# Values of two key blocks in one go on TensorE, a third exponential slot, and stack transfers four at a time

## The edit

TensorE takes two key blocks per `pv` step: it waits until the exponentials of the second block are written, then multiplies both blocks, 8 matmuls without anything in between; the count that frees slots still goes up after each block. `PT` gets a third slot. The planner gives such a step 250 ns and the columns of both blocks. The transfers of a stack go over four lanes, each with a count of its own: a transfer is issued when the one before it on its lane has landed, so at most four are under way. The planner's cost of a stack goes from 27000 to 28000 ns. To make room for the third slot, `attnT` takes the place of `xn`, and two waits say so.

```diff
-W_BANKS, ST_BANKS, PT_SLOTS = 3, 3, 2
+W_BANKS, ST_BANKS, PT_SLOTS = 3, 3, 3
+LANES = 4
...
+            if old >= 0:
+                prev = prev + [("dve", ("wo", old, 3))]
...
-            job("sp", ("stack", k, ot), 27000, at(0.2) if ot == 0 else at(0.7),
+            job("sp", ("stack", k, ot), 28000, at(0.2) if ot == 0 else at(0.7),
...
-            for v, (half, kb) in enumerate(PVS):
+            for v in range(1, NPV, 2):
+                half, kb = PVS[v]
...
+                cost = 250 + sum(4 * (BANK - max(j - 4 * half, 0) * P) / 2.4 for j in (kb - 1, kb))
...
-                job("pe", ("pv", k, g, v), mm(cols, 4) + 60, due, [("act", ("exp", k, g, PV_LAST[v]))] + free
+                job("pe", ("pv", k, g, v), cost, due, [("act", ("exp", k, g, PV_LAST[v]))] + free
...
-        attnT = sb("attnT", [P, 2, KC, 2 * P])
+        attnT = xn[:, :, :, :].rearrange("p i n (c t) -> p i (n c t)", c=KC).rearrange("p i (c t) -> p i c t", c=KC)
...
+                        turn = lane[n % LANES]
+                        if k or ot or n >= LANES:
+                            sp.wait_ge(*turn.upto(k, 3 * ot + n // LANES))
                         sp.dma_start(stack[term * DH:(term + 1) * DH, ot * HC * T:(ot + 1) * HC * T],
-                                     parts[:, which[term], kind, :]).then_inc(stacked[ot].sem, 16)
+                                     parts[:, which[term], kind, :]).then_inc(turn.sem, 16)
+                        n += 1
...
                 if c == 4:
-                    act.wait_ge(*stacked[0].upto(k, 12))
+                    for turn in lane:
+                        act.wait_ge(*turn.upto(k, 3))
...
+                    if k >= 2:
+                        dve.wait_ge(*full(("wo", k - 2, i + 2)))
...
-            def weighted_values(k, g, v):
-                half, kb = PVS[v]
-                pe.wait_ge(*exp_done.upto(k, g * NEX + PV_LAST[v] + 1))
-                if kb == 0:
+            def weighted_values(k, g, last):
+                half = PVS[last][0]
+                pe.wait_ge(*exp_done.upto(k, g * NEX + PV_LAST[last] + 1))
+                if PVS[last][1] == 1:
...
+                for v in (last - 1, last):
+                    kb = PVS[v][1]
+                    slot = ((k * NG + g) * NPV + v) % PT_SLOTS
+                    cols = BANK - max(kb - 4 * half, 0) * P
+                    for j in range(GH):
+                        h = g * GH + j
+                        mm = pe.matmul(O[32 * j:32 * j + VA, (half + 1) * BANK - cols:(half + 1) * BANK], Vaug[:, kb, h * VA:(h + 1) * VA],
+                                       PT[:, slot, j, 0:cols], start=(kb == 0), stop=(kb == 4 * half + 3), tile_position=(0, 32 * j))
+                    mm.then_inc(pv_done.sem, 1)
```

More of the change, by code:

```diff
@@ L224, in plan @@
                     o = (k * NG + g) * NPV + v - PT_SLOTS
-                    free = [("pe", ("pv", o // NPV // NG, o // NPV % NG, o % NPV))] if o >= 0 else []
+                    free = [("pe", ("pv", o // NPV // NG, o // NPV % NG, o % NPV | 1))] if o >= 0 else []
                 job("act", ("exp", k, g, u), ac(n * w), due, [("pe", ("st", k, g, u))] + free)
-            for v, (half, kb) in enumerate(PVS):
+            for v in range(1, NPV, 2):
+                half, kb = PVS[v]
                 due = gs + tg * PV_LAST[v] / NEX - 500
-                cols = BANK - max(kb - 4 * half, 0) * P
+                cost = 250 + sum(4 * (BANK - max(j - 4 * half, 0) * P) / 2.4 for j in (kb - 1, kb))
                 free = []
-                if kb == 0 and m + half >= 2:
+                if kb == 1 and m + half >= 2:
                     o = m + half - 2
                     free = [("act", ("ocopy", o // 2 // NG, o // 2 % NG, o % 2))]
-                job("pe", ("pv", k, g, v), mm(cols, 4) + 60, due, [("act", ("exp", k, g, PV_LAST[v]))] + free
-                    + ([("dve", ("v", k, i)) for i in range(4)] if g == 0 and v == 0 else []), PE_LAG)
+                job("pe", ("pv", k, g, v), cost, due, [("act", ("exp", k, g, PV_LAST[v]))] + free
+                    + ([("dve", ("v", k, i)) for i in range(4)] if g == 0 and v == 1 else []), PE_LAG)
             for t in range(2):
@@ L434, in build @@
         part1, rest1, part2, part3 = (Signal(sem(n), NW) for n in ("part1", "rest1", "part2", "part3"))
-        stacked = [Signal(sem(f"stacked{o}"), 12, step=16) for o in range(KC)]
+        lane = [Signal(sem(f"stack_lane{i}"), 6, step=16) for i in range(LANES)]
         moe_logits = Signal(sem("moe_logits"))
@@ L497, in send_stack @@
                     sp.wait_ge(*st_full.upto(k - 1, (2 * ot + 2) * NEX))
+                n = 0
                 for term in range(len(Q_PARTS)):
                     for stack, kind, which in ((QS, 0, Q_PARTS), (KS, 1, K_PARTS)):
+                        turn = lane[n % LANES]
+                        if k or ot or n >= LANES:
+                            sp.wait_ge(*turn.upto(k, 3 * ot + n // LANES))
                         sp.dma_start(stack[term * DH:(term + 1) * DH, ot * HC * T:(ot + 1) * HC * T],
-                                     parts[:, which[term], kind, :]).then_inc(stacked[ot].sem, 16)
+                                     parts[:, which[term], kind, :]).then_inc(turn.sem, 16)
+                        n += 1
             def store(k, h):
@@ L629, in first_part @@
                 if c == 4:
-                    act.wait_ge(*stacked[0].upto(k, 12))
+                    for turn in lane:
+                        act.wait_ge(*turn.upto(k, 3))
                 if c == 0 and k:
-                    act.wait_ge(*stacked[1].upto(k - 1, 12))
+                    for turn in lane:
+                        act.wait_ge(*turn.upto(k, 0))
                 act.activation(parts[:, 0, kind, hf * BANK:(hf + 1) * BANK], proj[:, c % 2, :], ACT.Copy).then_inc(part1.sem, 1)
@@ L1079, in max_unit @@
                 if i == 0:
-                    pe.wait_ge(*stacked[g // 2].upto(k, 12))
+                    for turn in lane:
+                        pe.wait_ge(*turn.upto(k, 3 * (g // 2) + 3))
                 for q in range(n):
@@ L1121, in weighted_values @@
                         pe.wait_ge(o_zero, 1)
-                if g == 0 and v == 0:
+                if g == 0 and last == 1:
                     pe.wait_ge(*empty(("v", k, 3)))
[L1124 to L1130, removed]
+                for v in (last - 1, last):
[7 more added lines that the diff above has]
+                    mm.then_inc(pv_done.sem, 1)
             def turn_outputs(k, g, t):
```

## The program it belongs to

```python
# layer 0: biases, rotary positions, masked scores
scores = jnp.einsum('bhqd,bhkd->bhqk', Q, K) / scale
scores = jnp.where(causal, scores, jnp.float32(-jnp.inf))
out = jnp.einsum('bhqk,bhkd->bhqd', jax.nn.softmax(scores, axis=-1), V)
# layer 1: scores * mask (masked scores count as 0), softmax of scores / T ** 0.5
```

## Baseline

| | |
|---|---|
| median of 3 runs | 1730.38 us (1730.19 to 1731.06) |
| the profiled execution's own time | 1736.93 us |
| its span, first to last instruction | 1735.2 us |
| TensorE busy | 1551.3 us, 89% |
| VectorE, ScalarE, GpSimd busy | 69%, 46%, 14% |
| mean granted TensorE clock | 0.947 of full speed |

### Its profile

The page is one execution under the profiler, slowest core; times in us unless marked ns, Lnnn a source line. Parts: engine busy times, 40 slices in busy tenths (PEclk is TensorE's granted clock), DMA queues, the critical chain, the costliest instruction groups (busy, mean ns, idle before and its releaser), DMA issues.

```text
span 1735.2 us, 26902 instructions
## 1 busy us (share of the span) xinstructions
PE 1551.3 (89%) x10398; PEld 807.8 (47%) x10398; DVE 1204.3 (69%) x2674; ACT 803.8 (46%) x1548; POOL 238.6 (14%) x196
## 2 busy tenths in 40 slices
PE   2787995999999999997959989899999998999998
PEld 1444443464445544463424644445444564446444
DVE  7864873767776777778747678676677677776871
ACT  1112443446555555634434456244555554553655
POOL 5221201102021211112011002010211121021000
PEclk9888897999999989998989999899999999999998
DMA  4336033042063206070230341502406150607000
GB/s 165 39 35 74 2 37 38 1 52 24 10 66 45 31 2 74 11 113 1 33 42 1 45 79 15 60 1 30 45 2 74 19 57 2 74 2 98 2 2 25
DMA packets 44095, 66.28 MB, mean 38 GB/s; under 512 B 7328, under 2 KB 18880, under 8 KB 43968
## 3 DMA queue, kind: packets, MB, share of 16 engines
q1 hardware_dynamic: 40800, 63.77, 28.9%
q10 hardware_dynamic: 3168, 0.79, 0.3%
HBM read 9.23 MB, written 4.19 MB: 8 GB/s over the span
## 4 chain that ended last, share of the span: by engine, by line
PE 75%; DVE 13%; DMA 6%; ACT 3%; issue 2%; SPq 1%; POOL 0%; DVEq 0%; ACTq 0%; POOLq 0%
PE WB L984 22%; PE O L1128 16%; PE WB L1083 14%; PE ST L1108 14%; DMA QS<-nmT 5%; PE ST L1111 3%; PE WB L1086 3%; DVE mxa L915 3%; ACT PT L673 2%; DVE rope_b L805 2%; PE WB L1136 1%; DVE mxb L915 1%; PE WB L1009 1%; PE WB L1050 1%; DVE WB L808 1%
## 5 line engine op out<-in xcount | busy, mean ns | idle before, releaser
L673 ACT ACTIVATE PT<-ST 128x512 f32<-128x512 f32 (+1 forms) x1216 | 626.1, 577 | 595.3 <-PE ST L1111 460.1
L915 DVE TENSOR_REDUCE mxa<-WB 128x1 f32<-128x512 f32 (+3 forms) x864 | 537.5, 664 | 161.6 <-PE WB L1086 94.5
L1108 PE MATMUL ST<-QS,KS 99*128 99x512 bf16 (+3 forms) x1536 | 436.3, 337 | 68.0 <-DMA QS<-nmT 53.4
L1083 PE MATMUL WB<-KS,QS 96*128 96x512 bf16 (+3 forms) x1536 | 454.8, 339 | 17.3 <-DVE proj L809 5.6
L1128 PE MATMUL O<-PT,Vaug 128*17 128x512 f32 (+3 forms) x3072 | 323.6, 497 | 5.6 <-ACT PT L673 3.3
L1108 PEld LDWEIGHTS ST<-QS,KS 99*128 99x128 bf16 x1536 | 149.6, 100 | 256.3 <-ACT PT L673 102.2
L1083 PEld LDWEIGHTS WB<-KS,QS 96*128 96x128 bf16 x1536 | 148.9, 100 | 251.4 <-DVE mxa L915 77.6
L915 DVE TENSOR_REDUCE mxb<-WB 128x1 f32<-128x384 f32 (+3 forms) x352 | 210.3, 635 | 24.1 <-PE WB L1086 22.4
L1086 PE MATMUL WB<-negmask,identb 128*128 128x128 bf16 x1024 | 204.4, 226 | 0.0
L1111 PE MATMUL ST<-negmaskT,identb 128*128 128x128 bf16 x1024 | 201.3, 225 | 0.0
L572 POOL TENSOR_TENSOR proj<-proj,parts 128x512 f32<-128x512 f32 x64 | 73.9, 1160 | 597.8 <-ACT parts L633 597.6
(11 more groups left out here) (140 smaller groups left out, 1402.9 us busy)
## 6 DMA issues: line engine op xcount, KB each, us to landing
QS<-parts SPq DMA_DIRECT2D x96, 256.0 KB, 13.7
KS<-parts SPq DMA_DIRECT2D x96, 256.0 KB, 15.2
x<-in_x SPq DMA_DIRECT2D x4, 1024.0 KB, 5.5
out<-x SPq DMA_DIRECT2D x8, 512.0 KB, 13.5
QS<-nmT ACTq DMA_DIRECT2D x32, 24.0 KB
w_q<-in_w_q SPq DMA_DIRECT2D x2, 256.0 KB, 6.2
w_k<-in_w_k SPq DMA_DIRECT2D x2, 256.0 KB, 6.1
cos<-in_cos SPq DMA_DIRECT2D x1, 512.0 KB, 5.4
```

Of the source, the lines that this page charges most:

```text
L673: act.activation(PT[:, q % PT_SLOTS, j:j + n, 0:wd], src, ACT.Exp, scale=float(SCALE[STAGES[k][1]])).then_inc(exp_done.sem, 1)
L915: dve.tensor_reduce(dst, bank, AX.X, ALU.max).then_inc(emptied, 1)
L1083: mm = pe.matmul(bank[:, q * wd:(q + 1) * wd], QS[0:KR, h + qb * P:h + (qb + 1) * P], KS[0:KR, h + seg * BANK:h + seg * BANK + wd], start= ...
L1108: mm = pe.matmul(ST[:, o + i * wd:o + (i + 1) * wd], KS[0:KM, h + kb * P:h + (kb + 1) * P], QS[0:KM, h + q0:h + q0 + wd], start=True, stop ...
```

## Measured

Change in run time: -1.7%.

The changed kernel takes 1700.35 us (1698.31 to 1706.47) where the kernel before takes 1730.29 on the same chip; the ratio is 0.9832 [0.9807, 0.9858]. That is 29 us, 1.7%, faster. The forecast was 1682 us: the time lies in its range, 1654 to 1712, but outside the 1670 to 1694 that the forecast proper was given. The profiled execution of after takes 1698.31 us, 38.6 less than that of before, which stood 6.5 above its median.

A forecast was written before the change was run, and what follows sets the result against it. TensorE's own work was taken to set the pace, apart from its waits for the maxima's transfer. Pairs -30, waits for exponentials +3 and lanes -21 sum to -48 us, giving 1682 us against 1730.38; range 1654 to 1712.

The forecast's parts named there:

- The switches: Value steps on TensorE: pairing removes 177 groups at 0.195 us each, 34.5 us of TensorE time.
- The lanes: Sends of the maxima meeting a stack: with at most four transfers ahead they take 10.9 us; -21 us, bounds 0 and -53.
- The rival by which a send waits for the whole stack whatever is under way: Stack transfers: sends wait for the stack's end despite lanes, so lanes gain nothing; 1703 us, chance 0.15.
- a send queues behind what was issued before it: Sends of the maxima during stacks: each waits for transfers issued earlier, 2.34 us apiece, plus 2.67 us of its own.
- The pairs' value at the end: Value steps in pairs: -30 us from saved switches and +3 us for waits on exponentials.
- What part comes out at the end?: Saved TensorE time: 0.87 of 34.5 us shortens the run, -30 us, between -27.6 and -34.5.
- The waits for exponentials: Pairs on TensorE wait for the second block's exponentials: +3 us, bounds 0 and 65 us.
- The slower rival: Pairs wait for exponentials, +65 us of idle time on TensorE, and all gain is lost; 1744 us, chance 0.08.
- the lanes do nothing for the sends: Sends wait for the stack's end, or by turns just as long, whatever is under way; 1703 us, chance 0.15.
- saved TensorE time turns into waits: Half of the 34.5 us saved on TensorE is lost waiting for VectorE or ScalarE; 1695 us, chance 0.15.
- The new order: The planner's new costs shift the order of all work; counted as 0 with +-12 us.
- ScalarE's waits for stacks: ScalarE waiting for stack landings (`KS<-parts`): left at 3.7 us in 3 waits; long waits were a sign of error.

The follow-up runs named there:

- e1: Kernel before with the four lanes alone, its order, two slots and single value steps untouched; ratio 0.9872 to the kernel before.
- e2: Kernel before with pairs and three slots but no lanes, in its old order, each pair at its second block's place; ratio 1.0195 to the kernel before.
- e3: Changed kernel (pairs and four lanes) in the order of the kernel before, each pair at its second block's place; ratio 1.0002 to the kernel before.
- e4: Changed kernel in its own order with all twelve stack transfers issued at once (twelve lanes); ratio 1.004 to the kernel before.
- e6: Changed kernel with two lanes in place of four, same order; ratio 0.9711 to the kernel before.
- e5: Changed kernel with single value steps instead of pairs, order planned anew at 250 ns plus columns each, four lanes and third slot kept; ratio 0.9757.
- e11: Changed kernel with single value steps, planned at 250 ns plus columns each, and two lanes instead of four; 1666.86 us, ratio 0.9621 to the kernel before.
- e12: Changed kernel with its pairs planned at the old price of two single steps; ratio 0.9766 to the kernel before.
- e8: Pairs and four lanes in the order of the kernel before, with 131 pairs split by the step that followed them; ratio 1.0057 to the kernel before.
- e9: Changed kernel with a fourth slot, order planned with it, two start-up loads left out so results are not the reference's; ratio 0.9804.

## Looking back

### Why the prediction was right and wrong

**The switches: right.** 177 groups fewer at 0.195 us were to save 34.5 us. The count fell from 369 to 192, and the sum of the switches from 72.0 to 37.7, by 34.3. TensorE's busy time fell by only 18.2 all the same, while the small gaps grew by 17.2 (81.2 to 98.4).

**The lanes: right, in size and in the main in cause.** The estimate of 10.9 us for a send behind four lanes stands against 9.3 to 11.2 in the chain. Waits fell to 28.8 us (forecast: about 30), the longest to 6.7 (some 8). The term was -21, and e1 gives -22; with pairs the lanes are worth more, 33 us from e2 to e3 and 36 from e4 to the changed kernel. The stack lands after 29.5 us, as forecast. The rival by which a send waits for the whole stack whatever is under way is ruled out by e1, e4 and e6: up to 22.2 us behind twelve, some 10 behind four, 4.5 to 6.2 behind two.

By the Trainium skill, DMA: Bandwidth & Descriptors, "Queues, rings and completion order", the DMA engines take turns between queues packet by packet, and a send would not stand behind all that the other queue holds. The totals of the three runs disagree: the wait goes with the transfers under way. But the packets of the trace show both. These are the queues' rows of the kernel before from the issue of the send at 255.16 us to its first packet (255.16 to 266.38), and from there to 276 us; q1 is SyncE's queue, q10 ScalarE's.

```profile
q1 hardware_dynamic: 700, 1.27, 107.7%
```

```profile
q1 hardware_dynamic: 501, 0.90, 89.1%
q10 hardware_dynamic: 99, 0.02, 3.1%
```

For 11.2 us the send moved nothing while 700 packets of the stack went ahead, 144 of which make a transfer; then its 99 packets came in between 501 more of the stack's. So "a send queues behind what was issued before it" is right for the first half of this wait and not for the second. The prediction's own send at 734.62, 3.1 transfers too long with only two ahead, showed that: its first packet moved 3.9 us after the issue, the others spread over 4.1 us among 240 of the stack's. Behind four lanes the first packet moved after 4.9 to 6.8 us (changed kernel), behind two after 1.4 to 2.8 (e6). The page's rule fits the second stretch; what kept the send out of the first is not shown.

**The pairs' value at the end: wrong.** The step that failed is "What part comes out at the end?", where 0.87 of 34.5 us was taken, with +3 us for waits. It put the pairs at -27. The changed kernel lies 7 us below e1 by the ratios and 12.8 by the profiled executions, with the new order in it. Like against like, pairs gave +34 and +22 us in the order of before (e2 against before, e3 against e1), and in orders planned at the new price for each +13 (changed against e5) and +16 (e6 against e11). e12, planned at the old price, lies 2 above e5, and 18 below e1, whose singles were planned at the old price too. So in four of six pairings pairs cost time, and in none did they bring 27. How much of a difference between two orders belongs to the pairs and how much to the order is not shown, since two orders for the same pairs already lie 11 us apart. The two pairings in the order of before are free of this, but that order was made for singles.

Where the 0.87 broke shows by phase, here for the changed kernel and, below it, for e1: phases 1, 3 and 4; start and end, length, busy PE, PEld, DVE, ACT, POOL, granted clock, DMA share, GB/s.

```profile
360.00:532.10 172.10, 166.91 (x1221) 88.69 (x1221) 124.38 (x281) 96.43 (x188) 22.92 (x17) 0.97 0.34 38
716.10:960.20 244.10, 215.01 (x1376) 116.87 (x1376) 170.62 (x396) 102.05 (x199) 32.16 (x27) 0.94 0.28 37
960.20:1189.10 228.90, 208.78 (x1353) 111.93 (x1352) 159.58 (x338) 101.02 (x198) 23.44 (x17) 0.94 0.28 37
```

```profile
364.30:542.40 178.10, 171.52 (x1221) 87.35 (x1221) 126.53 (x281) 97.77 (x189) 22.86 (x17) 0.96 0.33 37
730.50:966.80 236.30, 213.53 (x1379) 112.91 (x1379) 169.19 (x379) 103.19 (x199) 30.37 (x25) 0.96 0.27 36
966.80:1187.20 220.40, 202.57 (x1349) 106.44 (x1349) 160.37 (x346) 102.72 (x197) 23.25 (x17) 0.98 0.30 40
```

In phase 1 TensorE is busy for 97% of the time, and its 4.6 us less busy time come out as 6.0 us. Over phases 1, 2, 5, 6 and 7, the changed kernel wins 24.6 us against e1; at 22 switches a phase that is all of the 21.6 us that the switches are worth. The order is another one too, though: in the same phases pairs win 13.4 us from e11 to e6 and 24.3 from e5 to e12, but lose 9.0 from e1 to e3, in the order that was not planned for them. In phases 3 and 4 TensorE is busy for 88 and 91% and waits for other engines in between. There the switches fall by 9.1 us as well, yet the two phases grow by 16.3: the low clock costs 11.4 us more, stalls 9.7, small gaps 3.8 (the same sums, by phase). The granted clock in the rows goes from 0.96 and 0.98 to 0.94, and TensorE is busy for longer in spite of the switches.

The rows ahead of the prediction showed both kinds of phase: the earlier trace rows have 96% in one and 86% in the other. The step took a mean over them, as if the loss could not be more than the saving. In phases 0, 3 and 4, pairs took longer in all three of these pairings: by 3.5, 6.8 and 10.2 us from e1 to e3, by 7.1, 12.7 and 9.0 from e5 to e12, by 4.3, 9.6 and 7.5 from e11 to e6.

**The waits for exponentials: right in size, wrong as the measure.** The value steps wait 3.6 us in the changed kernel. The slower rival put the price of pairs into that row alone, 65 us of it. What the pairs cost stands in other rows: waits for `attn` and `proj` of VectorE in front of maxima (10.1 and 9.4 us, 5.3 and 5.6 before), small gaps everywhere, and the clock.

The rival nearest in number, *the lanes do nothing for the sends*, 1703 us, is ruled out in its cause by e1, e4 and e6. The one nearest in kind is *saved TensorE time turns into waits*, 1695 us, but half of the 34.5 was too mild, and it is not VectorE's load, which is the same 70% with singles (e1).

**The new order: undersized.** It stood at 0 with +-12 us. For singles it gave -20 (e1 to e5), for pairs -29 (e3 to changed). So the sum that was measured reads: lanes -22, order of singles -20, pairs +13, together -29; or by the other path, lanes -22, pairs in the old order +22, order for pairs -29, the same -29. By either path two terms erred by far, in opposite directions, and it is luck that the total fell into the range.

**ScalarE's waits for stacks** were named as a sign of error, and they came: 17.7 us. But e6 has 18.0 us of them and is 21 us faster, and e12 has 4.1 and is level with e5; what they cost could not be told apart from the order.

**Open.** Why a pair costs clock and stalls, most of all in phases 0, 3 and 4, is argued, not shown: a hold of 1.84 us in which no other step can feed VectorE and ScalarE fits e8 and e3, but the new order differs from the old in more than this. A lack of slots is excluded as far as 5 us can tell (e9). The price is not: with another one, pairs gained 11 us (e12), but no run tells the price from the chance of one order.

### What to carry to other kernels

Here time saved on the busiest engine came out whole only in phases where that engine hardly ever waits, and only in an order planned for the change; so sum it by phase, and where the engine waits for others, count a longer uninterrupted hold as a possible loss. Before a bigger step is credited with a gain, plan a new order for the smaller steps as well: here they gained more. A small urgent transfer waited longer the more transfers were under way, so let as few bulk transfers be under way as still keep the rate; two were enough here.

### What the runs showed of the hardware that was not expected

The meeting of value matmuls, which use column tiles, with other matmuls costs 0.096 us in and 0.098 us out, in every kernel alike (72.0 us / 369, 37.7 / 192). The change between bfloat16 and float32 is not the reason: where such matmuls follow each other without column tiles, the median loss is 6 ns or less (from the start times of the kernel before). The Trainium skill, TensorEngine Tiling (Array Packing), "Key Properties", says that a change of the tiling mode drains TensorE; the gaps agree, and here is their size.

Two transfers under way take the DMA engines less time for the same bytes than four. The queue's rows on the page of the changed kernel and of e6: packets, MB, share of 16 engines.

```profile
q1 hardware_dynamic: 40800, 63.77, 29.5%
```

```profile
q1 hardware_dynamic: 40800, 63.77, 20.6%
```

The stack's duration hardly differs (29.5 and 30.8 us), so the engines' time per packet is longer with four under way than with two, though not longer still with twelve (28.9% in e4), and the busy share of the DMA engines is no measure of what is left.

What the lower granted clock costs, with the same columns in every kernel, is least where TensorE stalls least (38.8 us in e11, with 135.5 us of stalls) and most in the three kernels that stall most (65.7, 67.5 and 76.5 us in e4, e2 and e3, with 205.2, 228.5 and 193.8). In between there is no strict order, and e1 took 26.8 us of stalls away with the clock's cost as before (58.6 and 59.4 us). So whether a removed wait also pays through the clock is not shown.
